# State-space scan: a fourth PSUM bank for spread inputs, one bank for the projections, five preparatory instructions on GpSimd

**Profiler page.** One profiled execution on the slowest core, in us unless ns is written; L12 is line 12 of the kernel. 1 busy time (PEld: TensorE's weight loads), 2 busy tenths in 40 slices (PEclk: granted clock), 3 DMA queues, 4 the chain that ended last, 5 costly groups with the idle time before them and its releaser, 6 DMA issues. The chain is left out here.

```text
span 2934.1 us, 44199 instructions
## 1 busy us (share of the span) xinstructions
PE 2016.4 (69%) x10762; PEld 685.1 (23%) x10762; DVE 2076.1 (71%) x4301; ACT 1270.3 (43%) x1555; POOL 802.7 (27%) x992
## 2 busy tenths in 40 slices
PE   4479999998666888861226767676676578887622
PEld 2221222221232222241211111111122222222421
DVE  6527777778576878757257889898945767886671
ACT  5758999995432545400014333333223325554000
POOL 2200000000131333310225666666611312333102
PEclk8689999999877999955657777777688779998555
DMA  4322112111142111120300000000001411111203
GB/s 149 91 72 65 56 56 59 53 43 32 43 115 55 46 42 45 35 90 0 105 0 0 1 0 0 0 0 0 0 0 38 125 48 44 47 42 33 86 0 104
DMA packets 131987, 133.56 MB, mean 46 GB/s; under 512 B 18240, under 2 KB 120768, under 8 KB 131648
## 3 DMA queue, kind: packets, MB, share of 16 engines
q1 hardware_dynamic: 130624, 129.95, 15.1%
q0 software_dynamic: 1280, 2.62, 0.3%
HBM read 68.80 MB, written 57.02 MB: 43 GB/s over the span
## 5 line engine op out<-in xcount | busy, mean ns | idle before, releaser
L584 ACT ACTIVATE h_pr<-h_s 128x1024 f32<-128x1024 f32 x512 | 498.0, 1022 | 112.1 <-PE h_s L623 100.9
L922 ACT ACTIVATE layer_attn_pr<-layer_attn_s 128x1024 f32<-128x1024 f32 (+2 forms) x384 | 327.5, 881 | 344.5 <-PE layer_attn_s L972 344.2
L677 DVE TENSOR_REDUCE h_top<-h_m 128x1 f32<-128x512 f32 x512 | 333.7, 681 | 103.4 <-PE h_m L600 102.5
L2310 POOL TENSOR_TENSOR all_v<-ss_st,ss_c_sb 128x512 f32<-128x512 f32 x256 | 345.3, 1351 | 214.3 <-DVE ss_st L2247 213.0
L907 POOL TENSOR_SCALAR_AFFINE_SELECT layer_attn_pr<-layer_attn_pr 128x256 f32<-128x256 f32 (+1 forms) x384 | 185.5, 483 | 502.7 <-ACT layer_attn_pr L922 502.5
L1052 DVE CUSTOM_DVE_ANT_0 layer_attn_masked_m<-layer_attn_m,layer_attn_ramp 128x384 bf16<-128x384 f32 (+1 forms) x512 | 303.6, 614 | 20.1 <-PE layer_attn_m L944 13.1
L944 PE MATMUL layer_attn_m<-layer_attn_ks,layer_attn_qs 64*128 64x128 bf16 (+3 forms) x1024 | 283.2, 321 | 49.3 <-DVE layer_attn_top L1052 37.0
L2247 DVE TENSOR_TENSOR_SCAN ss_st<-ss_decay,ss_u 128x512 f32<-128x512 f32 x256 | 310.2, 1212 | 0.0
L636 PE MATMUL h_o<-h_pr,h_vq 128*32 128x512 f32 x2048 | 273.6, 606 | 0.7 <-ACT h_pr L584 0.5
L2015 PE MATMUL ss_u<-ss_stack,ss_spread 96*128 96x512 bf16 x256 | 117.4, 471 | 177.9 <-DVE ss_st L2247 177.8
L623 PE MATMUL h_s<-h_qs,h_ks 64*128 64x512 bf16 x1024 | 221.9, 384 | 6.9 <-ACT h_pr L584 5.6
(11 more groups left out here) (347 smaller groups left out, 3080.6 us busy)
## 6 DMA issues: line engine op xcount, KB each, us to landing
layer_attn_qs<-stack_q SPq DMA_DIRECT2D x128, 98.0 KB
h_ks<-stack_k SPq DMA_DIRECT2D x128, 96.0 KB
stack_q<-layer_prep_q_part SPq DMA_DIRECT2D x96, 128.0 KB, 2.3
stack_k<-layer_prep_k_part SPq DMA_DIRECT2D x96, 128.0 KB, 2.3
layer_attn_ks<-stack_k SPq DMA_DIRECT2D x128, 96.0 KB
expert_planes<-layer_experts_in_zeros SPq DMA_DIRECT2D x16, 512.0 KB, 3.0
h_qs<-stack_q SPq DMA_DIRECT2D x64, 98.0 KB
stack_q<-hp_q_part SPq DMA_DIRECT2D x48, 128.0 KB, 2.3
```

Of the source, the lines that this page charges most:

```text
L584: act.activation(pr[2 * (p % 2) + p2][:, :, :], s_ps[p2][:, :, :], ACT.Exp, scale=1.0)\
L677: dve.tensor_reduce(top[g % 2][:, j % 2, j // 2, qt:qt + 1], m_ps[(g + n) % 2][:, :], AX.X, ALU.max, negate=True).then_inc(m_read, 1)
L922: act.activation(pr_of(g, u)[:, :, 0:w], s_ps[u % 2][:, :, 0:w], ACT.Exp, scale=SCALE)\
L2310: pool.tensor_tensor(hc[j % HC], st[j % STATES][:, :], c_sb[f][:, :], ALU.mult)\
```

**Starting point.**

| | before |
|---|---|
| median of 3 runs | 2931.57 us (2928.54 to 2933.2) |
| profiled execution, its own time | 2935.86 us |
| profiled execution, span | 2934.1 us |
| VectorE busy, whole span | 2076.1 us (71%) |
| GpSimd busy, whole span | 802.7 us (27%) |
| TensorE busy in 1700 to 1846 us | 102.20 of 146 us, granted clock 0.76 |
| VectorE, ScalarE, GpSimd busy in 1700 to 1846 us | 131.62, 49.01, 95.38 of 146 us |

**Reference program.**

```python
xz, gate = split(einsum('btd,ed->bte', rmsnorm(x, g1), W_in))
xz = silu(xz)                       # u
delta_g, b_g, c_g = params(xz)      # one delta, 16 b, 16 c for each group
delta = softplus(delta_g)
A = -exp(A_log)
deltaA = clip(delta[..., None] * A, -10.0, 10.0)
expA = exp(deltaA)
frac = where(abs(deltaA) < 0.0001, delta[..., None], (expA - 1.0) / (A + 1e-12))
Bu = frac * (b * u[..., None])
h_t = expA_t * h_(t-1) + Bu_t       # scan over the 512 positions
y = sum(h * c, axis=-1) * silu(gate)
x = x + einsum('bte,de->btd', y, W_out)
```

**Change tried.** The pair of banks `z0`, `z1` becomes one bank `z_ps`, and the ring of spread inputs has four banks. TensorE's order changes to fit: the input projection of the next batch is made at the end of the first half, its second part after ScalarE has emptied the first; the two gate projections are made after channels 1 and 3 of the second half. Five instructions of the preparation move from VectorE to GpSimd (`lost`, `log`, `da`, `small`, `frac`). The first of them was `(one - 1) - soft` in one instruction; now ScalarE subtracts the 1 in an instruction of its own (`less`) ahead of it. VectorE keeps `delta`, `whole` and `fb`.

```diff
-    HC, RING, STATES = 8, 3, 4
-    BANK = [j % RING for j in range(GS - 1)] + [1]
+    HC, RING, STATES = 8, 4, 4
-        z_ps = [sc.ps(f"z{i}", [P, S]) for i in range(2)]
+        z_ps = sc.ps("z_ps", [P, S])
...
# TensorE
-                def project(b):
-                    for c in range(HALF):
-                        pe.wait_ge(AG.sem, AG.at(b - 1, f"in{c}"))
-                        pe.matmul(z_ps[c][:, :], w_in[:, c * P:(c + 1) * P], zt[:, b, :], start=True, stop=True)\
-                          .then_inc(*PI(f"z{c}"))
+                def project(b, c):
                     if c == 0:
-                        pe.wait_ge(AW.sem, AW.at(b - 1, "yt"))
+                        pe.wait_ge(DW.sem, DW.at(b - 2, "add"))
                     else:
+                        pe.wait_ge(AI.sem, AI.at(b, "in0"))
+                    pe.matmul(z_ps[:, :], w_in[:, c * P:(c + 1) * P], zt[:, b, :], start=True, stop=True)\
+                      .then_inc(*PI(f"z{c}"))
+                def gate(b, c, last=False):
+                    if c == 0 and last:
                         pe.wait_ge(DW.sem, DW.at(b - 1, "add"))
+                    elif c == 0:
+                        pe.wait_ge(AI.sem, AI.at(b + 1, "in1"))
+                    else:
+                        pe.wait_ge(AG.sem, AG.at(b, "in0"))
...
-                    pe.wait_ge(DS.sem, DS.at(i if PRIOR[j] >= 0 else i - 1, f"st{PRIOR[j] % GS}"))
-                    pe.matmul(u_ps[BANK[j]][:, :], spread[0:STACK, j % 4, :], stack[f][q][:, :], start=True, stop=True)\
+                    pe.wait_ge(DS.sem, DS.at(i, f"st{j - RING}") if j >= RING else DS.at(i - 1, f"st{GS - RING + j}"))
+                    pe.matmul(u_ps[j % RING][:, :], spread[0:STACK, j % 4, :], stack[f][q][:, :], start=True, stop=True)\
...
-                            if f and not last and j == 0:
-                                project(b + 1)
+                            if f and j in (1, 3):
+                                gate(b, j // 2, last)
+                            if not f and not last and j == 14:
+                                project(b + 1, 0)
...
-                        if not f:
-                            for c in range(HALF):
-                                gate(b, c)
+                        if not f and not last:
+                            project(b + 1, 1)
...
# ScalarE
+                    act.wait_ge(OP.sem, OP.at(i - 1, "lost"))
                     act.activation(one[:, :], soft[:, :], ACT.Identity, bias=1.0).then_inc(*AP("one"))
+                    act.wait_ge(AP.sem, AP.at(i, "one"))
+                    act.activation(one[:, :], one[:, :], ACT.Identity, bias=minus[:, :]).then_inc(*AP("less"))
...
                     for f in range(HALF):
-                        if f and not last:
-                            project(b + 1)
...
+                        if not f and not last:
+                            project(b + 1)
                         if not f:
                             gate(b)
...
# VectorE (the definitions of the five are taken out)
                 def softplus(b, f):
-                    dve.wait_ge(DP.sem, DP.at(2 * b + f, "log"))
+                    dve.wait_ge(OP.sem, OP.at(2 * b + f, "log"))
+                    dve.wait_ge(OP.sem, OP.at(2 * b + f - 1, "da"))
...
-                prepare = {7: (lost_part,), 8: (log,), 9: (softplus,), 11: (delta_a,), 12: (where_small,), 13: (fraction,), 14: (whole_delta,), 15: (fraction_b,)}
+                prepare = {9: (softplus,), 14: (whole_delta,), 15: (fraction_b,)}
...
# GpSimd
+                            if not (last and f) and j in later_steps:
+                                later_steps[j](*after(b, f))
+                def lost_part(b, f):
+                    pool.wait_ge(AP.sem, AP.at(2 * b + f, "less"))
+                    pool.wait_ge(DP.sem, DP.at(2 * b + f - 1, "delta"))
+                    pool.tensor_tensor(lost[:, :], one[:, :], soft[:, :], ALU.subtract).then_inc(*OP("lost"))
+                def log(b, f):
+                    pool.wait_ge(OP.sem, OP.at(2 * b + f, "lost"))
+                    pool.wait_ge(AP.sem, AP.at(2 * b + f, "log"))
+                    pool.tensor_tensor(lost[:, :], logp[:, :], lost[:, :], ALU.subtract).then_inc(*OP("log"))
+                def delta_a(b, f):
+                    pool.wait_ge(DP.sem, DP.at(2 * b + f, "delta"))
+                    pool.wait_ge(AP.sem, AP.at(2 * b + f - 1, "decay"))
+                    pool.nop(nofuse=True)
+                    pool.tensor_scalar(da[:, :], delta[:, :], a_neg[:, :], -10.0, ALU.mult, ALU.max).then_inc(*OP("da"))
+                def where_small(b, f):
+                    pool.wait_ge(OP.sem, OP.at(2 * b + f, "da"))
+                    pool.wait_ge(DP.sem, DP.at(2 * b + f - 1, "whole"))
+                    pool.nop(nofuse=True)
+                    pool.tensor_scalar(small[:, :], da[:, :], -1e-4, None, ALU.is_gt).then_inc(*OP("small"))
+                def fraction(b, f):
+                    pool.wait_ge(AP.sem, AP.at(2 * b + f, "decay"))
+                    pool.wait_ge(DP.sem, DP.at(2 * b + f - 1, "fb"))
+                    pool.nop(nofuse=True)
+                    pool.tensor_scalar(frac[:, :], decay[f][:, :], 1.0, a_inv[:, :], ALU.subtract, ALU.mult)\
+                        .then_inc(*OP("frac"))
+                later_steps = {5: lost_part, 7: log, 9: delta_a, 10: where_small, 12: fraction}
```

More of the change, by code:

```diff
@@ L1906, in space_scan @@
     STACK = 3 * 4 * GH
-    HC, RING, STATES = 8, 3, 4
-    BANK = [j % RING for j in range(GS - 1)] + [1]
-    PRIOR = [max((n for n in range(j - GS, j) if BANK[n % GS] == BANK[j])) for j in range(GS)]
+    HC, RING, STATES = 8, 4, 4
     with Scope(nc, "ss") as sc:
         act_in = [sc.sb(f"in{i}", [P, S]) for i in range(2 * HALF)]
-        a_neg, a_inv = sc.sb("a_neg", [P, 1]), sc.sb("a_inv", [P, 1])
+        a_neg, a_inv, minus = (sc.sb(n, [P, 1]) for n in ("a_neg", "a_inv", "minus"))
         perm, spread = sc.sb("perm", [P, P], BF16), sc.sb("spread", [P, 4, P], BF16)
@@ L1934, in space_scan @@
         DW = steps("dve_out", "add")
-        PP, AP = steps("pe_prep", "d c s0 s1 b s2 s3"), steps("act_prep", "p0 abs soft p1 one log c s0 s1 decay s2 s3")
-        DP, OP = steps("dve_prep", "lost log delta da small frac whole fb"), steps("pool_prep", "rest p2")
+        PP, AP = steps("pe_prep", "d c s0 s1 b s2 s3"), steps("act_prep", "p0 abs soft p1 one less log c s0 s1 decay s2 s3")
+        DP, OP = steps("dve_prep", "delta whole fb"), steps("pool_prep", "rest p2 lost log da small frac")
         PU, PY = steps("pe_spread", by_channel("u")), steps("pe_sum", by_set("y"))
@@ L1962, in _ @@
                 w_in = PACK_S.of(wt, "w_in")
-                def project(b):
-                    for c in range(HALF):
-                        pe.wait_ge(AG.sem, AG.at(b - 1, f"in{c}"))
-                        pe.matmul(z_ps[c][:, :], w_in[:, c * P:(c + 1) * P], zt[:, b, :], start=True, stop=True)\
-                          .then_inc(*PI(f"z{c}"))
-                def gate(b, c):
+                def project(b, c):
                     if c == 0:
-                        pe.wait_ge(AW.sem, AW.at(b - 1, "yt"))
+                        pe.wait_ge(DW.sem, DW.at(b - 2, "add"))
                     else:
-                        pe.wait_ge(DW.sem, DW.at(b - 1, "add"))
-                    pe.matmul(z_ps[c][:, :], w_in[:, (HALF + c) * P:(HALF + c + 1) * P], zt[:, b, :],
+                        pe.wait_ge(AI.sem, AI.at(b, "in0"))
[3 more added lines that the diff above has]
+                    if c == 0 and last:
+                        pe.wait_ge(DW.sem, DW.at(b - 1, "add"))
+                    elif c == 0:
+                        pe.wait_ge(AI.sem, AI.at(b + 1, "in1"))
+                    else:
+                        pe.wait_ge(AG.sem, AG.at(b, "in0"))
+                    pe.matmul(z_ps[:, :], w_in[:, (HALF + c) * P:(HALF + c + 1) * P], zt[:, b, :],
                               start=True, stop=True).then_inc(*PG(f"z{c}"))
@@ L2030, in out @@
                     pe.wait_ge(DG.sem, DG.at(2 * b + 1, "gated"))
-                    pe.wait_ge(AI.sem, AI.at(b + 1, "in0"))
+                    pe.wait_ge(AG.sem, AG.at(b, "in1"))
                     for f in range(HALF):
-                        mm = pe.matmul(z_ps[0][:, :], PACK_S.of(wt, "w_out")[:, f * D:(f + 1) * D], gated[f][:, :],
+                        mm = pe.matmul(z_ps[:, :], PACK_S.of(wt, "w_out")[:, f * D:(f + 1) * D], gated[f][:, :],
                                        start=(f == 0), stop=(f == HALF - 1))
@@ L2038, in turn @@
                     pe.wait_ge(AW.sem, AW.at(b, "yt"))
-                    pe.wait_ge(AI.sem, AI.at(b + 1, "in1"))
                     for t in range(NT):
-                        mm = pe.transpose(z_ps[1][:, t * D:(t + 1) * D], yt[:, t * P:(t + 1) * P],
+                        mm = pe.transpose(z_ps[:, t * D:(t + 1) * D], yt[:, t * P:(t + 1) * P],
```

(44 more changed lines are left out.)

**Predicted.** The prediction took VectorE to set the scan's pace. Moved instructions (39 us) plus fewer spread waits (30 us) less GpSimd's in-order cost (4 us) gave 65 us saved, forecasting 2866 us, range 2835 to 2905 us.

**After the run.** Faster: a run takes 0.53% less time than it did.

| | before | after |
|---|---|---|
| median | 2933.20 us of 5 (2928.54 to 2934.83) | 2918.50 us of 5 (2909.46 to 2920.62) |
| ratio | | 0.9947, 95% interval 0.9929 to 0.9966 |
| profiled execution, its own time | 2935.86 us | 2909.46 us |
| profiled execution, span | 2934.1 us | 2907.7 us |
| start of the first spread multiplication to start of the last scan | 1554.7 to 2134.7 us: 580.0 us | 1563.0 to 2112.9 us: 549.9 us |

The kernel became faster by 14.7 us, about a quarter of the 65 us that were forecast. The profiled execution of the change is the shortest of its five, 9.0 us under their median. Where the 9.0 us lie is not known: the part behind the last scan, which the change hardly touches, is 794.8 us here and 796.2 to 804.1 us in the other seven traces of this document. So the length of the layer in the traces is given beside the medians where it helps.

A forecast was written before the change was run, and what follows sets the result against it.

The forecast's parts named there:

- the 65 us that were forecast: Whole change: predicted saving, 39 us of instructions plus 30 us of waits less 4 us for GpSimd.
- VectorE sets the pace, and a fourth bank takes about half of its waits for spread matmuls, 30 us: Scan: VectorE runs almost without gaps; TensorE running one channel further ahead removes about half of 57.2 us of waits, 30 us.
- 39 us of instructions come off the path: Preparation on VectorE: five instructions leave, rows of 45.1 us over 15 halves, estimated 39 us after overlap.
- 4 us for GpSimd working in order: Scan: allowance for later products, scans waiting for state buffers, and softplus and predicated copy waiting for GpSimd, 4 us.
- 1.16 us for each moved instruction: GpSimd: each of the five moved instructions priced like its own subtraction, 1.16 us, 87 us over 15 halves.
- The forecast's way to a slower kernel: GpSimd: three tensor_scalar instructions at 3.8 us each make it set the pace, 602 us, kernel 2952 us; chance of slower 0.08.
- GpSimd's idle time holds the work: GpSimd: its 214.3 us of idle time ahead of products holds the 87 us of moved instructions.
- The two parts add up: VectorE in the scan: 39 us from moved instructions and 30 us from the fourth bank are summed, less 4 us.

**Why the prediction was partly right.**

The main cause of the small gain: the move of the five instructions gave back more than it took off VectorE: with the banks and TensorE's order alone the kernel took 2901.3 us, 17.2 us less than the whole change. One of them, `frac`, comes right ahead of VectorE's predicated copy, and there VectorE waits for GpSimd. With `frac` alone back on VectorE the kernel took 2898.4 us, 20.1 us less than the whole change. The medians, one step after the other, with the banks always in place, and beside them the length of the layer in one trace of each (ScalarE's first instruction of the layer to the start of the last scan):

| kernel | median | step | layer | step |
|---|---|---|---|---|
| before | 2933.2 us | | 603.3 us | |
| banks and order alone | 2901.3 us | -31.9 | 566.5 us | -36.8 |
| and `lost`, `log` on GpSimd | 2893.7 us | -7.6 | 561.2 us | -5.3 |
| and `da`, `small` on GpSimd | 2898.4 us | +4.7 | 560.5 us | -0.7 |
| and `frac` on GpSimd (the whole change) | 2918.5 us | +20.1 | 578.2 us | +17.7 |

The 4.7 us of the fourth row are not in the layer: they lie behind its last scan, in a part that takes 794.8 to 804.1 us in the eight traces and that the edits hardly touch.

- **VectorE sets the pace, and a fourth bank takes about half of its waits for spread matmuls, 30 us: right.** With the banks alone that wait fell from 58.5 to 22.2 us and the kernel took 31.9 us less. The bank and the new order were not tried apart. TensorE does wait for the single z bank now, 18.2 us for ScalarE to empty it in that trace; the forecast had named such waits, and the gain came in spite of them.
- **39 us of instructions come off the path: wrong in effect.** 45.1 us of instructions went. But with only `lost` and `log` moved, 20.0 us of them, the time fell by 7.6 us: the wait for spread matmuls rose from 22.2 to 32.8 us, as VectorE comes to the next spread sooner than TensorE has it, and the first preparation became 2.3 us longer.
- **4 us for GpSimd working in order: the step that failed most.** VectorE waited 32.3 us for `frac`, 6.1 of them before the first channel, and the 16 predicated copies took 26.5 us where they take 11.3 with the banks alone. Those two are 32.3 + 15.2 = 47.5 us, more than the 45.1 us that went. With `frac` alone back on VectorE the wait ahead of the copy was 0.6 us and the kernel took 2898.4 us. The traces account for the layer's growth on top of the banks: -39 us by the forecast's estimate, +26.1 for `frac` behind the first preparation, +15.2 for the copies, +4.3 for spread matmuls (26.5 against 22.2) and +4.9 in the first preparation are +11.5 us, and the layer grew from 566.5 to 578.2, by 11.7.
- **1.16 us for each moved instruction: too low.** The two subtractions took 1.27 us, `small` 1.50, `da` and `frac` 2.00 and 2.01 us, 8.05 us a half and not 5.8. VectorE had needed 0.46 us for `da` and `frac`. The forecast's way to a slower kernel, that `da`, `small` and `frac` take 3.8 us each on GpSimd and make it set the pace, did not come; no row had shown that price.
- **GpSimd's idle time holds the work: right for the sum, and no help.** GpSimd still idles 72.9 us ahead of its products, and yet VectorE waits for it. What shows in the trace is when one result came: `decay` was ready at 1727.11 us, and `frac` started at 1730.56, behind `small` and two products in GpSimd's program, and ended at 1732.57. What more work on GpSimd costs by itself stays open. With one more subtraction in each half, of which nothing was wanted, 16.6 us of work ahead of `frac` or 23.5 us behind it, the medians were 2922.8 and 2924.5 us, which beside the kernel before on the same chip is 3 to 4 us more than the change and within the noise; in the traces the layer was 14.4 and 12.0 us longer. So a part of the 20.1 us may be GpSimd's load and not the hand-over of `frac`.
- **The two parts add up: wrong.** The banks alone gave 31.9 us and the move alone 16.5 us, together 14.7 us. With three banks VectorE reaches the copy later and waits 11.4 us for `frac`; with four it is quicker and waits 32.3 us.
- **The first preparation** has nothing to hide behind. From its first instruction on ScalarE to the first `fb` it takes 1562.27 - 1534.67 = 27.6 us after, 1553.36 - 1531.46 = 21.9 us before; these 5.7 us were in no term of the forecast. With the banks alone it is 22.7 us, so 4.9 of them are the move's.

The longer copies fit a port that two engines use in turn. In the change 15 of the 16 copies started 0.13 to 0.14 us behind a GpSimd product and took 1.71 to 1.73 us. In the kernel with `da`, `small` and `frac` back on VectorE, 15 started 0.15 to 0.16 us ahead of a product and took 0.69 to 0.73 us, and in one such half GpSimd's two products took 2.98 us instead of 2.48. The Trainium skill, page "SBUF — State Buffer", section "Who interferes with whom", says that VectorE and GpSimd share a pair of SBUF ports, which is an exclusive lock, that a VectorE instruction with two inputs in SBUF contends with a GpSimd instruction that reads SBUF, and that "Issue order, not op shape, decides who blocks"; for GpSimd's products the trace agrees. The change makes the longer copy the rule: the copy is released by the end of `frac`, and at that moment GpSimd starts its next product. The trace of the kernel before had shown such a meeting already: there `small` took 0.40 to 0.43 us in 9 of the 16 halves and 1.13 to 1.19 us in 7, as in this one, 0.42 us behind the product that started at 1730.49 us:

```profile
1730.91 1.13 DVE L2212 TENSOR_SCALAR ss_small<-ss_da 128x512 int32<-128x512 f32 x1
```

On the choice of engine, the Trainium skill, page "GPSIMD Engine Reference", section "4.1 Engine selection", calls GpSimd about twice as slow for two-input elementwise work and roughly at line rate for one input. The subtractions agree (1.27 us against 0.67 on VectorE). The one-input instructions do not: 2.00 us for `da` against 0.46 us on VectorE, and here the measurement decides.

**What to carry to other kernels.**

Work moved to an engine with idle time is priced by when its result is wanted, and not by the sum of idle time alone: look at what the receiving engine has queued ahead of it, and keep an instruction that the bottleneck engine wants next where it was. Two improvements that relieve the same engine are not added up: ask of each what the engine will wait for once the other is in place. Where VectorE and GpSimd both work from SBUF, look at what GpSimd starts when it releases an instruction of VectorE: here 15 of 16 copies so released met GpSimd's next product and took 1.0 us longer.

**What the runs showed of the hardware that was not expected.**

- tensor_scalar of 128x512 f32 on GpSimd is slower than a subtraction of two tensors: 2.00 us with two operations, 1.50 us with one comparison to int32, against 1.16 to 1.27 us for the subtractions in the same trace. (The added subtraction, of a tensor from itself, took a mean of 1.04 us in one place and 1.47 us in the other.)
- A tensor_scalar of VectorE also pays for meeting GpSimd: `frac` on VectorE took a mean of 0.46 us in the kernel before and 1.24 us with the other four instructions on GpSimd, where it took 0.48 us in the first half, with no product beside it, and 1.25 to 1.36 us in the 15 others, each begun 0.18 to 0.30 us behind a product. In that first half it began 0.62 us behind GpSimd's `small`, which took 1.57 us, and did not wait for its end: this one meeting with a tensor_scalar of GpSimd cost VectorE nothing.
- The scan, with one operand in SBUF and one in PSUM, did not pay: 1.19 to 1.22 us in every kernel, however busy GpSimd was.
